# Attention scores of a post-norm transformer layer: row tiles against row pairs in seven block products

### What does this kernel compute?

```python
B, S, H = (4, 2048, 2048)
qkv = jnp.einsum('bsh,oh->bso', hidden_states, w_qkv) + b_qkv
q, k, v = jnp.split(qkv, 3, axis=-1)
scores = jnp.einsum('bqh,bkh->bqk', q, k) / scaling      # scaling = sqrt(2048)
probs = jax.nn.softmax(scores, axis=-1)
context = jnp.einsum('bqk,bkh->bqh', probs, v)
out = jnp.einsum('bsh,oh->bso', context, w_out) + b_out
# then: x = layernorm(x + out); x = layernorm(x + ffn(x)), the ffn with 4-bit weights and low-rank terms
```

### Which lines change?

The 8 row tiles are taken in pairs and the keys in two halves, so that the scores become eight sub-blocks (`SUB`) of 2 row tiles x 2 blocks of 512 keys, each made by seven block products of 8 matmuls: 448 matmuls. VectorE forms the sums of x (`xt_sum`), the sums of G's rows (`gs_a`, `gs_b`) and three sums of products per sub-block; the softmax takes a maximum per sub-block, corrected when a pair of row tiles is complete (`s_ww`, `s_finish`). The p x q bias product moves to bank 2, and the tail of stage G is followed by one scores product instead of parts of three. The probabilities, the sums `s_tp` and the panels of x lie elsewhere; panels 0, 1 and 4 take the place of G's rows, panels 4 and 5 are issued before the stage's last products, 6 and 7 behind them. Loads of wv and wo are issued in another order. The order of VectorE's list is written out at the end.

```diff
+    XKP = [D0, D0 + 8192, B0 + 40960, B0 + 49152, D0 + 16384, A0 + 57344, B0 + 24576, B0 + 32768]
+    WVP = [B0 + 57344, B0 + 40960, B0 + 49152, A0 + 57344, B0 + 24576, B0 + 32768, B0 + 57344, B0 + 40960]
+    s_xt1 = [at(f"s_xt1{f}", [128, 8, 512], BF16, off) for f, off in enumerate((B0 + 40960, B0))]
+    s_xt2 = [at(f"s_xt2{f}", [128, 8, 512], BF16, off) for f, off in enumerate((B0 + 49152, B0 + 8192))]
+    s_xt4 = [at(f"s_xt4{f}", [128, 8, 512], BF16, off) for f, off in enumerate((B0 + 16384, B0 + 24576))]
+    s_p = [at(f"s_p{k}", [128, 2, 4, 512], BF16, off) for k, off in enumerate((A0 + 57344, B0 + 57344))]
...
+        SUB = [(0, 0), (1, 0), (0, 1), (1, 1), (2, 0), (2, 1), (3, 0), (3, 1)]
+        LAST_SUB = [2, 3, 5, 7]
+        HEAD_S = [(0, 1), (1, 1), (0, 2), (1, 2), (0, 5), (1, 5), (0, 6), (1, 6), (0, 7), (1, 7), (0, 4), (0, 3), (1, 4),
+                  (2, 1), (1, 3), (3, 1), (2, 5), (2, 6), (2, 2), (2, 7), (3, 5), (2, 4), (3, 6), (2, 3), (3, 2), (3, 7)]
+        ORD_S = HEAD_S + [k for k in sorted(((m, s) for m in range(8) for s in STEPS),
+                                            key=lambda k: 7 * k[0] + 2 * STEPS.index(k[1])) if k not in HEAD_S]
+        PS = {k: i + 1 for i, k in enumerate(ORD_S)}
...
+            for j, last in ((0, (2, 3)), (1, (3, 3)), (2, (6, 5)), (3, (6, 6))):
+                e.wait_ge(p_s, PS[last])
                 e.dma_start(s_pan[1][j][:, :, :], xk[j, :, :, :]).then_inc(d_pan[j], 16)
...
+            e.wait_ge(p_s, PS[5, 3])
+            e.dma_start(s_pan[1][4][:, :, :], xk[4, :, :, :]).then_inc(d_pan[4], 16)
+            e.wait_ge(d_tr[4], 16)
+            e.wait_ge(d_tr[5], 16)
+            e.dma_start(s_pan[1][5][:, :, :], xk[5, :, :, :]).then_inc(d_pan[5], 16)
+            e.wait_ge(p_s, 56)
+            for j in range(6, 8):
+                e.dma_start(s_pan[1][j][:, :, :], xk[j, :, :, :]).then_inc(d_pan[j], 16)
+            for n in (2, 3, 6, 7):
+                e.wait_ge(d_tr[n], 16)
...
             for n in range(NT):
...
+                e.wait_ge(v_nrm, 2 * n + 2)
+                e.dma_start_transpose(s_pt[:, :, n * 128:n * 128 + 128],
+                                      s_p[(n // 2) % 2][:, n % 2, :, :].rearrange("p k t -> p (k t)")).then_inc(d_tr[n], 16)
...
+            def s_product(m, s):
+                n, F = SUB[m]
+                bank = {1: BETA, 6: BETA, 7: BETA, 4: BETA, 5: GAMMA, 3: GAMMA, 2: ALPHA}[s][m]
+                if s == 1:
+                    if m == 0:
+                        rows_of(0, 4)
+                    if m < 4:
+                        e.wait_ge(vc_11, 5 + m)
                     else:
...
+                        e.wait_ge(v_mx, VS[m - 4, "a11"])
+                elif s == 2:
+                    if m == 0:
+                        rows_of(0, 8)
+                    if m < 2:
+                        e.wait_ge(vc_12, 7 + m)
+                    else:
+                        e.wait_ge(v_mx, VS[m - 2, "a12"])
+                elif s == 5:
+                    if m < 2:
+                        e.wait_ge(ac_21, 7 + m)
+                        e.wait_ge(v_c, 1)
+                    else:
+                        e.wait_ge(a_exp, AS[m - 2, "21"])
+                    e.wait_ge(v_gs, GS["a", n] - 2)
+                    e.wait_ge(v_xt, XT[1, F])
...
+                else:
+                    e.wait_ge(v_mx, VS[m, "a22"])
+                    e.wait_ge(v_gs, GS["b", n])
+                    if m == 0:
+                        e.wait_ge(d_xo[2], 16)
+                        e.wait_ge(d_xo[3], 16)
+                for c in range(8):
+                    mm = e.matmul(pb[bank][:, :], s_lhs(n, s, c), s_rhs(F, s, c),
+                                  start=(c == 0 and s in (1, 5, 2)), stop=(c == 7),
+                                  skip_group_check=(s not in (1, 5, 2)))
+                mm.then_inc(p_s, 1)
...
             for N, s in ORD_G:
                 product(N, s)
...
+                if (N, s) == (7, 7):
+                    s_product(*ORD_S[0])
+            s_product(*ORD_S[1])
+            e.wait_ge(v_cacc, DC)
+            e.wait_ge(v_const, 2)
+            e.wait_ge(ac_21, 7)
+            for i in range(NT):
+                mm = e.matmul(pb[2][:, i:i + 1], s_cacc[:, i * 128:i * 128 + 128], s_one[:, 0:1],
+                              start=True, stop=True)
+            mm.then_inc(p_c, 1)
+            for m, s in ORD_S[2:]:
+                s_product(m, s)
...
+            def exps(m):
+                n, F = SUB[m]
+                h = n % 2
+                e.wait_ge(v_mx, VS[m, "x12"])
+                e.wait_ge(v_sm, SM[m])
+                if F == 0 and n == 1:
+                    e.wait_ge(p_c, 1)
+                elif F == 0 and n >= 2:
+                    e.wait_ge(d_tr[2 * n - 4], 16)
+                    e.wait_ge(d_tr[2 * n - 3], 16)
+                src = {"11": s_t[:, m % 2, :], "21": pb[BETA[m]][:, :], "22": s_u3s[:, m % 2, :], "12": s_u2[:, m % 2, :]}
+                for k in EXP:
+                    row, half = int(k[0]) - 1, int(k[1]) - 1
+                    e.activation(s_p[h][:, row, F + 2 * half, :], src[k], AF.Exp, bias=s_be[:, h, row, F:F + 1], scale=RSQH,
+                                 accum_out=s_sm[:, h, row, F, half:half + 1]).then_inc(a_exp, 1)
+                if m in LAST_SUB:
+                    e.wait_ge(v_sm, SM["w", n])
+                    e.activation(s_ww[:, h, :, :], s_dd[:, h, :, :], AF.Exp).then_inc(a_exp, 1)
...
+            exps(6)
+            exps(7)
...
+            def xt_sum(kind, F):
+                q = slice(512 * F, 512 * F + 512)
+                if kind == 1:
+                    if F == 0:
+                        e.wait_ge(pc_12, 6)
+                    else:
+                        e.wait_ge(pc_22, 8)
+                elif kind == 2:
+                    e.wait_ge(pc_12, 7 + F)
+                    e.wait_ge(v_xt, XT[1, F])
+                elif kind == 3:
+                    e.wait_ge(v_xt, XT[1, F])
+                else:
+                    e.wait_ge(pc_12, 8)
+                    e.wait_ge(v_xt, XT[2, F])
+                for j in range(2):
+                    c, c2 = slice(4 * j, 4 * j + 4), slice(8 + 4 * j, 12 + 4 * j)
+                    if kind == 1:
+                        e.wait_ge(d_xo[j], 16)
+                        e.tensor_sub(s_xt1[F][:, c, :], s_xos[j][:, :, q], s_xq[:, c, q]).then_inc(v_xt, 1)
+                    elif kind == 2:
+                        e.wait_ge(d_xo[2 + j], 16)
+                        e.tensor_sub(s_xt2[F][:, c, :], s_xos[2 + j][:, :, q], s_xt1[F][:, c, :]).then_inc(v_xt, 1)
+                    elif kind == 3:
+                        e.wait_ge(d_xo[2 + j], 16)
+                        e.tensor_sub(s_xos[j][:, :, q], s_xos[2 + j][:, :, q], s_xos[j][:, :, q]).then_inc(v_xt, 1)
+                    else:
+                        e.tensor_sub(s_xt4[F][:, c, :], s_xq[:, c2, q], s_xt2[F][:, c, :]).then_inc(v_xt, 1)
+
+            CACC = [0, 1, 3, 6, 9, 12, 15, 16, 16]
...
+                if (N, s) == (6, 2):
+                    xt_sum(1, 0)
+                elif (N, s) == (6, 3):
+                    xt_sum(3, 0)
+                    xt_sum(2, 0)
+                elif (N, s) == (7, 2):
+                    xt_sum(1, 1)
...
+            def gs_a(n):
+                if n < 2:
+                    e.wait_ge(pc_22, 7 + n)
+                    e.wait_ge(pc_u2, 7 + n)
+                    e.wait_ge(ac_21, 8)
+                    e.wait_ge(vc_11, 8)
+                    e.wait_ge(vc_22, 8)
+                    e.wait_ge(vc_12, 8)
+                else:
+                    e.wait_ge(p_s, PS[LAST_SUB[n - 2], 6])
+                e.tensor_add(s_su3[:, n % 2, 0, :, :], g_block(n, 1, 0), g_block(n, 1, 1)).then_inc(v_gs, 1)
+                e.tensor_sub(g_block(n, 1, 0), g_block(n, 0, 0), g_block(n, 1, 0)).then_inc(v_gs, 1)
+                e.wait_ge(v_gs, GS["a", n] - 2)
+                e.tensor_sub(s_su3[:, n % 2, 1, :, :], s_su3[:, n % 2, 0, :, :], g_block(n, 0, 0)).then_inc(v_gs, 1)
+
+            def gs_b(n):
+                if n < 2:
+                    e.wait_ge(pc_12, 7 + n)
+                else:
+                    e.wait_ge(p_s, PS[LAST_SUB[n - 2], 3])
+                e.wait_ge(v_gs, GS["a", n])
+                e.tensor_sub(s_su3[:, n % 2, 2, :, :], g_block(n, 0, 1), s_su3[:, n % 2, 1, :, :]).then_inc(v_gs, 1)
...
                 h = n % 2
...
+                if s == 7:
+                    e.wait_ge(a_exp, AS[m, 7])
+                    e.tensor_add(s_u3s[:, m % 2, :], pb[GAMMA[m]][:, :], s_u3s[:, m % 2, :]).then_inc(v_mx, 1)
+                    e.wait_ge(v_mx, VS[m, "a22"])
+                    e.reduce_max(s_mx[:, h, 1, F, 1:2], s_u3s[:, m % 2, :], AX.X).then_inc(v_mx, 1)
+                elif s == 2:
+                    e.wait_ge(p_s, PS[m, 2])
+                    e.wait_ge(a_exp, AS[m, 1])
```

(174 more changed lines are left out.)

128 lines of the change are left out of this document (81 added, 47 removed).

### What does the profiler show before the change?

How to read it: one execution, slowest core, us unless ns; L and a number is a source line. 1 busy time by engine, 2 the same in 40 slices (tenths; PEclk the granted TensorE clock), 3 DMA queues, 4 the chain that set the end, 5 groups by cost and what they waited for, 6 DMA issues and landing times.

```text
span 1470.2 us, 20579 instructions; the slowest of 8 cores (1465.8 to 1470.2 us)
## 1 busy us (share of the span) xinstructions
PE 1445.8 (98%) x6836; PEld 646.9 (44%) x6836; DVE 979.0 (67%) x1170; ACT 338.1 (23%) x537; POOL 134.4 (9%) x185
## 2 busy tenths in 40 slices
PE   6999999999999999999999999999999999999997
PEld 2444444444444444444444444444444444444443
DVE  1688653444453338799988788488696588783857
ACT  4101211122212202123321123321233211333112
POOL 1100000000000000000003210022200033000210
PEclk9999999999999999999999999999999999999999
DMA  9995548623449537542247961059921379413497
GB/s 177 171 156 86 89 90 138 114 33 76 93 87 163 96 116 242 154 137 80 72 96 114 155 122 57 19 95 189 137 72 37 72 121 181 84 54 87 65 209 299
DMA packets 92085, 170.37 MB, mean 116 GB/s; under 512 B 40659, under 2 KB 49363, under 8 KB 83792
## 3 DMA queue, kind: packets, MB, share of 16 engines
q0 software_dynamic: 25472, 80.88, 35.9%
q1 hardware_dynamic: 65936, 87.13, 20.6%
q10 hardware_dynamic: 576, 1.05, 0.3%
HBM read 165.99 MB, written 46.15 MB: 144 GB/s over the span
## 4 chain that ended last, share of the span: by engine, by line
PE 96%; DMA 2%; DVE 0%; issue 0%; ACT 0%; DVEq 0%; ACTq 0%; POOL 0%; POOLq 0%
PE pb L640 46%; PE pb L819 21%; PE pb L702 8%; PE pb L719 8%; PE pb L502 7%; PE pb L854 4%; DMA zd<-s_cp 1%; PE pb L657 1%; PE pb L485 1%; DMA s_wf<-wq 1%; PE pb L771 1%; PE pb L669 0%; PE pb L856 0%; PE pb L838 0%; PE pb L747 0%
## 5 line engine op out<-in xcount | busy, mean ns | idle before, releaser
L819 PE MATMUL pb<-s_po,s_x 128*128 128x512 bf16 x864 | 192.6, 379 | 0.1
L640 PE MATMUL pb<-s_x1t,s_wu 128*128 128x512 f16 x768 | 177.5, 379 | 0.0
L819 PE MATMUL pb<-s_po,s_x2s 128*128 128x512 bf16 x672 | 148.0, 379 | 1.9 <-DVE s_cp L1344 1.6
L340 POOL DMA_DIRECT2D zd<-s_cp x112 | 97.0, 1054 | 546.3 <-DVE s_cp L1344 529.9
L1277 DVE SCALAR_TENSOR_TENSOR s_wu<-s_q8u,s_su 128x2048 bf16<-128x2048 int8 x64 | 143.6, 2283 | 0.0
L819 PEld LDWEIGHTS pb<-s_po,s_x 128*128 128x128 bf16 x864 | 83.5, 98 | 103.0 <-issue 4.4
L1035 ACT ACTIVATE s_cp<-pb 128x512 f32<-128x512 f32 x112 | 65.6, 598 | 259.8 <-PE pb L819 151.8
L640 PE MATMUL pb<-s_tf,s_su 128*128 128x512 f16 x512 | 120.0, 379 | 0.0
L640 PEld LDWEIGHTS pb<-s_x1t,s_wu 128*128 128x128 bf16 x768 | 72.8, 98 | 90.7 <-issue 6.9
L1297 DVE SCALAR_TENSOR_TENSOR s_po<-s_q8w,s_sdl 128x4096 bf16<-128x4096 int8 x24 | 106.0, 4418 | 8.6 <-DMA s_q8w<-dnq 8.5
L719 PE MATMUL pb<-s_wo,s_ct 128*128 128x512 bf16 x512 | 111.2, 379 | 0.0
(11 more groups left out here) (182 smaller groups left out, 1739.1 us busy)
## 6 DMA issues: line engine op xcount, KB each, us to landing
zd<-s_cp POOLq DMA_DIRECT2D x112, 256.0 KB, 10.4
s_q8u<-upq SPq DMA_DIRECT2D x64, 256.0 KB, 2.7
s_q8w<-dnq SPq DMA_DIRECT2D x28, 512.0 KB, 6.0
s_w<-wk POOLq DMA_DIRECT2D x8, 1024.0 KB, 17.3
s_w<-xk POOLq DMA_DIRECT2D x8, 1024.0 KB, 19.9
s_w<-wv POOLq DMA_DIRECT2D x8, 1024.0 KB, 9.0
s_z<-xr SPq DMA_DIRECT2D x8, 1024.0 KB, 16.2
s_wo<-wo POOLq DMA_DIRECT2D x8, 1024.0 KB, 17.4
```

What stands on the lines that cost most here:

```text
L340: e.dma_start(zd[i, :, q:q + 512], s_cp[k][:, :], accum_op=ALU.add).then_inc(d_ba[k], 16)
L640: mm = e.matmul(out, lhs(N, s, c), rhs(N, s, c), start=(c == 0 and s in (1, 5, 2)), stop=(c == 7), skip_group_check=(s not in (1, 5, 2)))
L819: mm = e.matmul(pb[bank][:, :], down_lhs(F, s, c, r), po_slot(F, kind)[:, c, :], start=(c == 0 and s in (1, 2, 5)), stop=(c == 7), skip_gr ...
```

### How long did it take before?

| | |
|---|---|
| median of 3 runs | 1477.19 us (1475.39 to 1479.86) |
| the profiled execution's own time | 1471.73 us |
| its span, slowest core (core 4) | 1470.2 us; the cores 1465.8 to 1470.2 us |
| mean granted TensorE clock | 0.998 to 0.999 |
| TensorE busy | 1445.8 us, 98% of the span |
| VectorE busy | 979.0 us, 67% |
| ScalarE busy | 338.1 us, 23% |
| TensorE's share of the chain that ended last | 96% |

### What was expected?

TensorE was taken to bound the kernel where the change acts. From 1477.2 us, minus 13.8 for removed matmuls, plus 4 at the start and 3.5 at the end gave 1470.9; the forecast was 1470.5 us, range 1464.5 to 1476.0.

### Did it help?

The kernel now needs 0.61% more time.

| | before | after |
|---|---|---|
| median | 1477.19 us | 1485.96 us |
| ratio to before, 95% interval | | 1.0061, 1.0036 to 1.0086 |
| span of the profiled execution, slowest core | 1470.2 us (core 4) | 1483.9 us (core 2) |
| TensorE busy | 1445.8 us | 1428.1 us |
| VectorE busy | 979.0 us | 1027.2 us |

The change made the kernel slower by 0.6%. Some executions of a kernel show one die at a lower granted clock and are slower (1670.39 us in one of the five of the changed kernel); the medians in this document count them, the ratios leave them out. The last three rows are one profiled execution each: the scores gave 10.4 us back, and behind them 23.6 us were lost between the start of P x and its step 5, and 1.5 us more after it.

A forecast was written before the change was run, and what follows sets the result against it.

The forecast's parts named there:

- The removed matmuls: Scores on TensorE: 64 of 512 matmuls go, worth 64 x 0.216 = 13.8 us if TensorE waits no more than before.
- waits at the start of the stage: Start of the scores: sums over x delay G's sum about 1.5 us, exponentials 1.3 us late, 1 us around; taken as 4.
- VectorE's load: Scores stage: some 80 us of VectorE work fall into about 97 us, so the total fits and list order decides.
- The end of the stage: Around steps 5 and 6 of P x: TensorE waits about 6 us instead of 2.5, so 3 to 4 more.
- should land in time: Loads of the panels: expected to arrive in time; no cost for them in the sum.
- VectorE's list at the end: After the scores: last product's sums stand behind `s_tp` sums; last two row tiles normalised about 10 us after scores end.
- The strongest way to a slower kernel: All eight sub-blocks 1.5 us late, panels or transposes costing 6 us: 1481 us; chance of slower by over 0.3%: 0.10.

The follow-up runs named there:

- the kernel with both edits: Changed kernel with x's panels 5 to 7 held behind the last two transposes and the `s_tp` sums moved behind the last normalisation: 1479.5 us, ratio 1.002.

### Why the kernel became slower and the prediction was wrong

The prediction forecast 1470.5 us (1464.5 to 1476.0), a gain; the median was 1485.96 against 1477.19 before, a loss of 0.6%.

**The main cause.** The last two transposes of the probabilities, on one queue, shared the DMA engines with three 1 MB panels of x issued from 330.7 us on, eight us ahead of them. The first of the two held the queue from 339.2 us for 11.85 us and landed near 355 us, behind the panels (353.3); the second could be issued only at 351.1 us and landed at 356.8. That is 17.6 us for the pair, and TensorE, which needs both and the sums of them for step 5 of P x, stood still for 23.5 us. With the three panels held behind the transposes, and nothing else altered, the pair took 6.9 us, the wait fell to 13.8 us and the kernel took 1475.89 us, ratio 1.0008 (0.9991 to 1.0025) to the kernel before. Two extra 1 MB loads put into the kernel before the change made its last transpose land after 19.9 us instead of 6.0 and cost 1.0% (ratio 1.0101, 1.0077 to 1.0125). Both directions are shown. The Trainium skill, page "DMA: Bandwidth & Descriptors", section "Issuing engines are not separate DMA queues", says that DMAs started by the scalar, sync or gpsimd engine all run on the same 16 DMA engines and interleave. The traces agree: the transposes come by SyncE, the panels by GpSimd, and the DMA share is 1.02 to 1.03 from 336 to 354 us.

**The removed matmuls** were to be worth 64 x 0.216 = 13.8 us. Right: with 4 us expected back in waits at the start of the stage, 9.8 us were left; the stage became 10.4 us shorter (117.38 to 107.01), with 3.2 us in which TensorE was not busy, among them 1.9 us for exponentials.

**VectorE's load** was to be about 80 us in a stage of 97. About right: 76.5 us busy in the 107.0 us from the first scores product to the start of P x. It fits, and the order decides, as was said.

**The end of the stage** was to cost 3 to 4 us more than before. This step failed, and it alone turns the sign: it cost 23.6 us up to step 5 and 1.5 us after it. Step 5 was to be ready about 18 us behind the start of P x: 10 for the last softmax, 4.8 for each transpose, the rest for sums. Measured were 37.5 us: 14.0 until the first of the last two transposes was issued, 17.6 for the pair, 5.9 for sums. The term that was mis-sized most is the transpose. Its price was taken from the last transposes of the kernel before, beside which at most one panel was in flight, and the panels were dismissed with "should land in time". They did land in time, and TensorE never waited for one. What was missed is what they do to others on the way. The trace of the kernel before already held that price: its first two transposes, issued at 251.9 and 259.4 us beside the panels of x, landed after 21.6 and 15.9 us, the last panel landing at 271.2. The same seems to have struck one step earlier in the changed kernel, though no run moved those panels: beside panels 2 to 4, issued from 302 to 307 us, the transposes of row tiles 4 and 5 took 13.3 and 12.7 us; VectorE stood 4.2 us for one of them, with the last scores' sum behind it in its list, and GpSimd held panel 5 for them for 23.3 us, so that it left in one burst with 6 and 7, eight us ahead of the last transposes.

A smaller slip adds to it. The kernel before was said to wait 2.5 us around its step 5, with one product in the 4.3 us from 347.39 to 351.69 us. Its trace has two products there, and TensorE waited 0.8 us, so that the prediction's own 6 us of waiting would have been about 5 us more than before, not 3 to 4.

**VectorE's list at the end** was named in the prediction, as the sums ahead of the last softmax and the sums ahead of step 5. It is the second cause, hidden by the first. With only those `s_tp` sums moved, the last normalisation began 7.3 us earlier and the kernel was no faster (1487.9 us, ratio 1.0088): the transposes landed at 355.1 and 356.9 us, when the panels were through. With the panels held as well, step 5 still waited 10.5 us although all data had landed by 340.3 us; with the same operations in the order of need the two waits there are 1.7 and 1.2 us and the kernel takes 1467.69 us where the kernel before takes 1472.70, ratio 0.9955 (0.9937 to 0.9972). So the gain of the block products is real, and it shows with the traffic and the order both mended.

**The clock** was not in the sum. TensorE stopped at 339.2 us with the clock at 1.00; the granted clock was 0.66 on average from 342 to 348 us and 0.50, the 1.2 GHz level, from 348 to 366, and 13 matmuls after the wait took 5.47 us, 0.42 us each, where 13 x 0.216 = 2.8 us is the price at full clock: about 2.7 us. The Trainium skill, page "TensorE: Matmul & The Clock Gate", section "Back-to-back issue gap", gives for a single isolated matmul of N columns a gap of N/1.2 ns at the cold level and N/2.4 + 2.5 ns at the warm one, 427 and 216 ns for 512 columns; the 0.42 and 0.216 us here agree. For a sustained stream it has about 131 ns at 512 columns; here 432 matmuls in a row took 93.26 us, 0.216 us each, and the measurement decides.

**The strongest way to a slower kernel** was told as every sub-block 1.5 us late plus 6 us at the end, 1481 us. The sub-blocks were not late (3.2 us in all) and the end was late by four times as much, so that the sum comes within 5 us of the measured time is luck.

What stays open: the kernel with both edits was 3.3 us shorter in the trace than the one with the panels held alone, yet not in the timed runs (1.0020 against 1.0008, intervals overlapping). How a single panel of the three counts was not tried, nor VectorE's full order of need with the panels left where they were.

### What carries over to other kernels?

Price a transfer on the critical path with what will be in flight beside it, not with its median in the kernel before, and look in the trace for the stretch where such traffic already runs: here it held a transpose of 21.6 us beside a median of 4.8; and ask of every prefetch not only whether it lands in time but whom it slows. Where a short transfer is awaited at a stage boundary, let the large prefetches behind it wait for its landing, if their own deadline allows. After one wait is removed look at the order of the list of the engine behind it: here it hid 10 us.

### What did the runs show of the hardware?

- A transposing DMA beside several 1 MB loads landed shortly after the loads, whenever it was issued: issued at 339.2 us it landed at 355.0, issued at 332.1 at 355.1, with the last panel landing near 353 us both times. In the kernel before, two issued at 251.9 and 259.4 us landed at 273.5 and 275.3, the last panel at 271.2.
- In such traffic its instruction can hold SyncE's queue for most of that time (10.4 to 19.0 us, against 1.3 to 3.9 us with at most one load in flight), and the next transpose of the queue is issued only then. It need not: one held the queue for 2.2 us and landed after 13.3.
- The granted clock stayed at 1.00 where TensorE waited 1.7 and 1.2 us, and fell to 0.50 where it waited 10.5, 13.8 and 23.5 us.
- On VectorE, an addition over 2,048 bf16 columns took 1.22 us and one over 1,024 took 0.69 us, less than double.
